# A fused adaLN block on eight cores: VectorE's side work placed one operation at a time, K and V taken out by VectorE alone, two additions moved into accumulating transfers

## The edit

The order of VectorE's side work comes from a small model in the program (`step_times`, `side_steps`): a list for each head (`SIDE`), and each operation is put at the first step at which it is estimated to fit ahead of the next eviction. Statistics, centring and scaling are separate operations. `VALUES` becomes empty: ScalarE evicts no K and V. The addition of beta to x and the addition of the bias row to h become transfers that accumulate in SBUF; the bias row is made once by units R, and the matmul that added it to each output projection goes, but for tile 0. M 3, 4 and 5 move to the heads 4, 6 and 10. LayerNorm of the new x of tiles 0 to 3 is deferred to heads 11 to 13 and reads the tile back from DRAM. Eleven instead of twelve tiles are gated in head 14. SyncE's transfers are reordered, `h2` has two buffers.

```diff
-GATED = 12
+GATED = 11
...
-        u += [("V", 0, 1), ("V", 0, 2), ("V", 0, 3), ("Q", 0, 2), ("Q", 0, 3)]
+        u += [("V", 0, 2), ("V", 0, 1), ("V", 0, 3), ("Q", 0, 2), ("Q", 0, 3)]
...
             if h == 2:
-                u += [("M", 3, 0), ("M", 3, 1)]
+                u = [("R", 0, 0), ("R", 0, 1)] + u
+            if h == 4:
+                u = [("M", 3, 0), ("M", 3, 1)] + u
+            if h == 6:
+                u = [("M", 4, 0), ("M", 4, 1)] + u
+            if h == 10:
+                u += [("M", 5, 0), ("M", 5, 1)]
         else:
             u += [("K", g, 2), ("K", g, 3)] + [("V", g, j) for j in range(4)]
-            if h == 3:
-                u += [("M", 4, 0), ("M", 4, 1)]
     if h == 14:
-        u += [("G", 0, 0), ("M", 5, 0), ("M", 5, 1), ("O", 13, 0), ("O", 13, 1)]
+        u += [("G", 0, 0), ("O", 13, 0), ("O", 13, 1)]
...
-SUMS = ([(0, s) for s in (13, 15, 17, 27, 29, 31)] + [(1, s) for s in (4, 6, 26, 28, 30)]
-        + [(2, s) for s in (2, 7, 9, 11, 13, 18, 20, 22, 26, 28)] + [(3, s) for s in (7, 9, 13)]
-        + [(4, 17), (4, 24)] + [(h, 24) for h in range(5, 11)])
+DEFERRED = 4
+TURNS = list(range(DEFERRED, 10)) + [0, 1, 10, 2, 3, 11] + list(range(12, NT))
...
+def side_steps():
...
+    for n in range(NSTEP):
+        free = max(free, CLOCK[n]) + due[n]
+        nxt = next((m for m in range(n + 1, NSTEP) if due[m] > 0.0), NSTEP)
+        while left:
+            h, p = left[0]
...
+            cost = COST.get(p[0], 1.35)
+            if n < soon or free + cost > CLOCK[nxt] + SLACK:
+                break
+            at[p] = n
+            free += cost
+            left.pop(0)
...
-VALUES = [u for u in ORDER if u[0] in "KV" and u[1] in (1, 2) or u in (("K", 3, 0), ("K", 3, 1))]
+VALUES = []
...
     def x_and_beta(q, t):
-        if t < NT - 1:
-            q.wait_ge(sem["exp_done"], STEPS * (t + 1) + 28)
+        if t == 0:
+            q.wait_ge(sem["gamga_done"], 1)
+        if 2 <= t < 12:
+            q.wait_ge(sem["exp_done"], STEPS * (t + 1) + 16)
         q.wait_ge(sem["xr_in%d" % (t % 2)], 16 * (t // 2 + 1))
-        q.tensor_tensor(xr[t % 2][:, :], xr[t % 2][:, :], BETGA[:, :], ALU.add
-                        ).then_inc(sem["xrb_done"])
+        q.dma_start(xr[t % 2][:, :], BETGA[:, :], accum_op=ALU.add
+                    ).then_inc(sem["xrb_in%d" % (t % 2)], 16)
+
+    def bias_row(q, t):
...
+        if t >= 2:
+            q.wait_ge(sem["exp_done"], min(STEPS * (t + 1) + 6, NSTEP))
+        q.dma_start(hb[t % 6][:, :], bob[:, :], accum_op=ALU.add
+                    ).then_inc(sem["hbo_in%d" % (t % 2)], 16)
...
-            q.matmul(out, sel[:, :], cols(borow, j, 512), start=False, stop=True
+            if g == 0:
+                q.matmul(out, sel[:, :], cols(borow, j, 512), start=False, stop=True
+                         ).then_inc(sem["unit_done"])
+                yield
+        if kind == "R":
+            q.matmul(out, sel[:, :], cols(borow, j, 512), start=True, stop=True
                      ).then_inc(sem["unit_done"])
...
         if kind == "O":
+            if g > 0:
+                q.wait_ge(sem["hbo_in%d" % (g % 2)], 16 * ((g + 1) // 2))
             q.tensor_tensor(cols(pre[g % 2], j, 512), ps, cols(hb[g % 6], j, 512), ALU.add
                             ).then_inc(sem["unit_free"])
...
+    def new_stat(q, t):
+        if t < DEFERRED:
+            q.wait_ge(sem["x_in%d" % (t % 2)], 16 * (NT // 2 + t // 2 + 1))
+        q.drain()
+        moments(q, lane_of(t), newest(t)).then_inc(sem["ln3_stat"])
...
-            if h == 1 and s in (19, 22):
-                clamp_ga(q, s // 22)
...
-            if h >= 2 and s == 1:
-                chain_a(q, h - 2)
-            if h >= 2 and s == (12 if h == 4 else 4):
-                chain_b(q, h - 2)
...
+            for what, t in (p for p in AT if AT[p] == n):
+                if what == "sum":
+                    accumulate(q, t)
...
+                if what == "pre_stat":
+                    pre_stat(q, t)
+                if what == "pre_centre":
+                    pre_centre(q, t)
```

More of the change, by code:

```diff
@@ L117, with step_times @@
 QUOTA, ENDS = pace()
-SUMS = ([(0, s) for s in (13, 15, 17, 27, 29, 31)] + [(1, s) for s in (4, 6, 26, 28, 30)]
-        + [(2, s) for s in (2, 7, 9, 11, 13, 18, 20, 22, 26, 28)] + [(3, s) for s in (7, 9, 13)]
-        + [(4, 17), (4, 24)] + [(h, 24) for h in range(5, 11)])
+UNIT_US = {"T": 0.44, "C": 0.44, "Q": 1.74, "K": 1.74, "V": 1.73, "O": 1.73, "B": 1.73, "M": 1.05,
+           "R": 0.22, "E": 1.73, "G": 2.5}
+def step_times():
+    blocks = [1.15] * BLOCKS * NT
+    for k in range(len(FIRST), len(ORDER)):
+        u = ORDER[k]
+        first = ENDS[k - 1] + 1 if k > len(FIRST) else 0
+        for m in range(first, ENDS[k] + 1):
+            blocks[m] += UNIT_US[u[0]] / (ENDS[k] + 1 - first)
+    clock = [0.0]
+    for n in range(NSTEP + 8):
+        clock.append(clock[-1] + max(1.95, blocks[min(n // 2, BLOCKS * NT - 1)]) / 2)
+    return clock
@@ new lines, with side_lists @@
+CLOCK = step_times()
+DEFERRED = 4
+TURNS = list(range(DEFERRED, 10)) + [0, 1, 10, 2, 3, 11] + list(range(12, NT))
+def side_lists():
+    side = {h: [] for h in range(NT)}
+    side[1] = [("stat", 4), ("stat", 5), ("centre", 4), ("scale", 4), ("clamp", 0), ("spread", 0),
+               ("centre", 5), ("scale", 5), ("clamp", 1), ("spread", 1), ("sum", 24), ("sum", 25)]
+    side[2] = [("pre_stat", 0), ("sum", 26), ("pre_centre", 0), ("pre_scale", 0), ("sum", 27),
+               ("sum", 28), ("stat", 6), ("stat", 7), ("sum", 29)]
+    side[3] = [("pre_stat", 1), ("sum", 30), ("pre_centre", 1), ("pre_scale", 1), ("centre", 6),
+               ("scale", 6), ("centre", 7), ("scale", 7), ("sum", 31), ("sum", 32)]
+    for h in range(4, NT):
+        t = h - 2
+        g = h // 2 + 2
+        work = [("pre_stat", t), ("pre_centre", t), ("pre_scale", t)]
+        if h == 14:
+            work = [("pre_stat", t), ("gate_max", 0), ("pre_centre", t), ("pre_scale", t),
+                    ("gate_sum", 0), ("gate_keep", 0), ("gate_part", 0)]
+        more = {4: (33, 34, 35, 36), 5: (37, 38, 39), 6: (40, 41), 7: (42, 43), 8: (44, 45), 9: (46, 47)}
+        if h in (12, 13):
+            a = h - 11
+            work = [("new_stat", a), ("pre_stat", t), ("new_centre", a), ("new_scale", a),
+                    ("pre_centre", t), ("pre_scale", t)]
+            if h == 13:
+                work.append(("new_stat", 3))
+            work.append(("new_stat", t))
+            if h == 13:
+                work += [("new_centre", 3), ("new_scale", 3)]
+            work += [("new_centre", t), ("new_scale", t)]
+        if g <= LAST and h % 2 == 1:
+            work += [(w, i) for i in (2 * g, 2 * g + 1) for w in ("centre", "scale")]
+        if t >= DEFERRED and h not in (12, 13):
+            work += [("new_stat", t), ("new_centre", t), ("new_scale", t)]
+            if h == 11:
+                work += [("new_stat", 0), ("new_centre", 0), ("new_scale", 0)]
+        work += [("sum", k) for k in more.get(h, ())]
+        if g <= LAST and h % 2 == 0:
+            work += [("stat", 2 * g), ("stat", 2 * g + 1)]
+        side[h] = work
+    return side
@@ new lines @@
+SIDE = side_lists()
+COST = {"stat": 1.6, "pre_stat": 1.6, "new_stat": 1.6, "clamp": 2.2, "spread": 1.5,
+        "gate_max": 0.8, "gate_sum": 1.2, "gate_keep": 1.3, "gate_part": 1.3}
+EVICT = {"Q": 0.8, "K": 0.8, "C": 0.8, "T": 0.8, "M": 0.8, "R": 0.8, "B": 0.8, "V": 0.8, "O": 0.8,
+         "E": 0.9, "G": 0.5}
+LAG = {"centre": ("stat", 6), "pre_scale": ("pre_stat", 6), "new_scale": ("new_stat", 6),
+       "gate_sum": ("gate_max", 4)}
+SLACK = 0.3
+AFTER = {}
+VALUES = []
+HEAD0 = {("stat", 2): 1, ("stat", 3): 1, ("centre", 2): 5, ("scale", 2): 5, ("centre", 3): 9,
+         ("scale", 3): 9, ("sum", 16): 13, ("sum", 17): 15, ("sum", 18): 17, ("sum", 19): 21,
+         ("sum", 20): 23, ("sum", 21): 27, ("sum", 22): 29, ("sum", 23): 31}
@@ new lines, in side_steps @@
+def side_steps():
+    due = [0.0] * (NSTEP + 1)
+    for k in range(len(FIRST), len(ORDER)):
+        u = ORDER[k]
+        if u not in VALUES:
+            due[2 * ENDS[k] + 2] += 2.2 if u[:2] == ("M", 5) else EVICT[u[0]] + (1.0 if u[0] == "Q" and u[2] % 2 == 1 else 0.0)
+    for n in range(8, NSTEP, 8):
+        due[n] += 0.8
+    at, free = dict(HEAD0), 0.0
+    left = [(h, p) for h in range(NT) for p in SIDE[h]]
+    for n in range(NSTEP):
[3 more added lines that the diff above has]
+            h, p = left[0]
+            soon = STEPS * h + (2 if p[0] == "pre_stat" else 0)
+            soon = max(soon, AFTER.get(p, 0))
+            if p[0] in LAG:
+                what, lag = LAG[p[0]]
+                lag += 2 if p[0] == "new_scale" and p[1] < DEFERRED else 0
+                soon = max(soon, at[what, p[1] | 1 if what == "stat" else p[1]] + lag)
+            if p[0] in ("clamp", "spread"):
+                soon = max(soon, 2 * ENDS[UNIT["M", 2, 1]] + 3)
+            if p[0] == "gate_max":
```

(139 more changed lines are left out.)

186 lines of the change are left out of this document (96 added, 90 removed).

## The computation

```python
mod = (silu(c) @ wmod).reshape(8, 6, 1, -1)
sa, ca, ga, sb, cb, gb = (mod[:, k] for k in range(6))
ga = (2 * (ga >= 0) - 1) * maximum(abs(ga), 0.25)      # gb likewise
h = layernorm(x) * (1 + ca) + sa
Q, K, V = h @ wq + bq, h @ wk + bk, h @ wv + bv        # reshaped (not transposed) to 16 x 2048 x 64
ctx = softmax(Q @ K.T / 8) @ V
out = ctx @ wo + bo + h
x = x + ga * (layernorm(out) * gamma + beta)
h = layernorm(x) * (1 + cb) + sb
g = softmax(h @ gate_w + gate_b)
w = g * (g >= 0.1)
w = w / sum(w)
x = x + gb * sum_e w[:, e] * (h @ expert_w[e] + expert_b[e])
```

## Where the time went without the edit

| what | value |
|---|---|
| time, median of 3 runs | 1085.61 us (1084.9 to 1103.58) |
| profiled execution, its own time | 1083.71 us |
| span of the profiled core (slowest of 8: 1078.1 to 1082.2) | 1082.2 us |
| PE busy | 1016.5 us (94%) |
| DVE busy | 650.2 us (60%) |
| ACT busy | 522.1 us (48%) |
| POOL busy | 100.3 us (9%) |
| granted TensorE clock, mean of each core | 0.987 to 0.992 |
| exponentials, first and last start | 61.6 us, 638.9 us |

### Its profile

One profiled execution on the slowest core, in us unless ns is written; L12 is line 12 of the kernel. 1 busy time (PEld: TensorE's weight loads), 2 busy tenths in 40 slices (PEclk: granted clock), 3 DMA queues, 4 the chain that ended last, 5 costly groups with the idle time before them and its releaser, 6 DMA issues.

```text
span 1082.2 us, 22466 instructions; the slowest of 8 cores (1078.1 to 1082.2 us)
## 1 busy us (share of the span) xinstructions
PE 1016.5 (94%) x9028; PEld 512.4 (47%) x9028; DVE 650.2 (60%) x830; ACT 522.1 (48%) x630; POOL 100.3 (9%) x138
## 2 busy tenths in 40 slices
PE   0769998999999999999998999999999999999998
PEld 0345645445555455655544444444444444444443
DVE  5536676666765667656446458435653334847976
ACT  1127977899999999999997960000000000000000
POOL 1200102101011110000121121011010100000000
PEclk9789999999999999999999999999999999999999
DMA  8996845453242522403266555555022222010033
GB/s 250 200 185 221 159 135 157 128 114 84 80 112 76 118 70 73 105 31 80 54 115 123 83 92 108 165 78 78 1 39 39 35 44 78 1 63 15 1 156 155
DMA packets 84232, 105.63 MB, mean 98 GB/s; under 512 B 51969, under 2 KB 58113, under 8 KB 84130
## 3 DMA queue, kind: packets, MB, share of 16 engines
q0 software_dynamic: 23312, 42.03, 21.1%
q1 hardware_dynamic: 57698, 62.15, 20.4%
q10 hardware_dynamic: 3120, 0.01, 0.2%
HBM read 101.90 MB, written 16.78 MB: 110 GB/s over the span
## 4 chain that ended last, share of the span: by engine, by line
PE 85%; DMA 6%; DVE 3%; DVEq 3%; issue 1%; ACT 1%; POOL 1%; ACTq 0%; SPq 0%; POOLq 0%
PE P L740 39%; PE P L680 12%; PE P L661 11%; PE P L587 9%; PE P L598 5%; PE P L619 5%; DMA wv_sb<-wv 4%; DMA mod<-wmod 2%; PE P L630 2%; ACT PT L515 1%; DVE mod L806 1%; DVEq L922 1%; PE P L623 1%; DVEq L905 1%; PE P L555 0%
## 5 line engine op out<-in xcount | busy, mean ns | idle before, releaser
L515 ACT ACTIVATE PT<-P 128x1024 bf16<-128x1024 f32 x512 | 492.1, 1025 | 66.1 <-PE P L663 56.8
L1123 DVE SCALAR_TENSOR_TENSOR facc<-P,wgate,facc 128x1024 bf16<-128x1024 f32 x88 | 113.0, 1284 | 139.2 <-PE P L740 137.9
L680 PEld LDWEIGHTS P<-Vt,PT 128*128 128x128 bf16 x4096 | 140.1, 98 | 116.6 <-issue 116.3
L680 PE MATMUL P<-Vt,PT 128*128 128x65 bf16 x4096 | 170.7, 195 | 7.3 <-DVE ct L906 6.6
L740 PE MATMUL P<-wv_sb,h2T 128*128 128x512 bf16 x512 | 112.1, 379 | 0.0
L740 PE MATMUL P<-wk_sb,h2T 128*128 128x512 bf16 x512 | 111.3, 379 | 0.0
L740 PE MATMUL P<-wo_sb,h2T 128*128 128x512 bf16 x512 | 110.8, 379 | 0.0
L740 PE MATMUL P<-wq_sb,h2T 128*128 128x512 bf16 x432 | 94.2, 379 | 0.0
L661 PE MATMUL P<-Qn,Kt 64*128 64x512 bf16 x256 | 82.8, 385 | 2.0 <-DVE Qx L877 1.9
L663 PE MATMUL P<-Qx,Kt 64*128 64x512 bf16 x256 | 82.9, 385 | 0.0
L661 PE MATMUL P<-Qx,Kt 64*128 64x512 bf16 x256 | 82.2, 381 | 0.6 <-ACT PT L515 0.6
(11 more groups left out here) (147 smaller groups left out, 911.3 us busy)
## 6 DMA issues: line engine op xcount, KB each, us to landing
mod<-wmod POOLq DMA_DIRECT2D x32, 512.0 KB, 4.9
xin<-x SPq DMA_DIRECT2D x16, 512.0 KB, 5.2
mod<-wmod SPq DMA_DIRECT2D x16, 512.0 KB, 10.0
xr<-x SPq DMA_DIRECT2D x16, 512.0 KB, 4.6
xnew<-xr SPq DMA_DIRECT2D x16, 512.0 KB, 2.6
wq_sb<-ew POOLq DMA_DIRECT2D x16, 256.0 KB, 6.2
wk_sb<-ew POOLq DMA_DIRECT2D x16, 256.0 KB, 6.0
wv_sb<-ew POOLq DMA_DIRECT2D x16, 256.0 KB, 6.2
```

The lines of the kernel that those rows point to most:

```text
L515: q.activation(PT[n % 4][:, :], S[n % 3][:, :], AF.Exp, bias=-3.0, scale=0.125).then_inc(sem["exp_done"])
L680: mm = q.matmul(pv3[:, b, :], cols(PT[n % 4], 4 * i + b, 128), v4[:, h % 4, 2 * p + i, :], start=(p == 0 and i == 0 and b == 0), stop=(p = ...
L1123: q.scalar_tensor_tensor(acc, ps[:, :], w, acc, ALU.mult, ALU.add).then_inc(sem["job_free"])
```

## Measured

New time over old: 0.9901, so faster.

The changed kernel took 1075.26 us (median of 4 runs), the kernel before 1085.77 us in the same rounds: a ratio of 0.9901, 95% interval 0.9879 to 0.9924, so 10.5 us faster. A ratio compares only executions in which no die of four cores ran slower at a lower clock, so it is not the quotient of the two medians. The profiled execution took 1073.68 us, with a span of 1072.1 us on its slowest core (1064.4 to 1072.1 over the eight).

The account below looks back on a forecast made before the run. In the attention stage ScalarE's exponentials were taken to set the pace as long as TensorE's filler and VectorE's side work keep up; 9 + 5 + 3 - 3 = 14 us, from 1085.6 to about 1071 us, range 1060 to 1084 us.

Parts of the forecast that it names:

- First term: From 146 to 216 us, heads 2 and 3: side work put singly and mod units moved give back 9 of 12 us.
- Second term: Head 14 loses its two mod units with their sign chain and a twelfth of its gate work: 5 of 7 us.
- Third term: ScalarE gives up 8.5 and 5.0 us of K and V evictions; it ends last only in heads 3 to 5: 3 us.
- Fourth term: Mod units add 2.2 us more in heads 4, 6 and 10, of which about 1 us each shows: minus 3.
- slow case: Late accumulating transfers, or VectorE waits blocking evictions: 1.5 us in each of 14 heads, gain lost, about 1107 us.
- The end of head 1 stays overfull: At the end of head 1 some 4 us of the first stretch's loss were expected to remain.
- the dropped bias matmuls: Worth 0.22 us each, 6 us in all, but most stand in heads that ScalarE limits; nothing counted.

## Review

### Why the prediction was nearly right in its sum and wrong in its terms

A head means here the stretch of its 32 exponentials, and its time is the median of eight cores. A unit is a piece of TensorE's filler work between the exponentials' matmuls; mod units broadcast a modulation row. The kernel took 1075.26 us against 1085.77 us (0.9901, interval 0.9879 to 0.9924). Forecast were 1071 us, 1060 to 1084 us, and no move over 2% as the likeliest case. The forecast sum was +9 +5 +3 -3 = 14 us; 10.5 us came.

**The main cause** of the gain is the single placement of VectorE's side work, the LayerNorm operations and modulation sums that it does between evictions: one operation at a step, or two where they fit. With that work put back into clumps in heads 2 to 9 (up to four operations together at the fixed steps of the kernel before, whether they fit ahead of the next eviction or not), and all else as changed, the kernel took 1088.6 us, 1.0054 of the kernel before: 1.5% or 16 us more than with single placement. The clumps lengthened heads 2, 3, 4, 5, 6 and 8 by 3.1, 2.9, 3.0, 3.7, 1.1 and 1.5 us. VectorE works in program order, and all filler units share one PSUM bank. In one such place four side operations of 1.3 us stood ahead of one eviction; they stopped TensorE, then the scores behind it, then ScalarE. TensorE's waits for VectorE's evictions in heads 2 to 5 were over 10 us in clumps, 0.3 us singly and 7.0 us in the kernel before. After the worst stall of the kernel before, 16 matmuls took 3.53 us instead of 1.75 us, at a granted clock of 0.57.

Two limits belong to this. The six heads add up to 15 us. Of these only the 6.0 us of heads 2 and 3 are gain over the kernel before; heads 4 to 8 took 166.7 us before and 167.0 us changed, and there the single placement keeps free the modulation work that the change moves in. And with the clumps and the modulation work both back, the kernel took 1083.83 us, 0.9998 of the kernel before: on the slowest core, which is the time, the whole gain is gone (the medians of the heads add up to 5 us less than before, against 13 us for the changed kernel). Single placement with the modulation work at its old place was not run, so what moving it adds in the time is open.

**First term, 9 us back from heads 2 and 3 by single placement and two pairs of mod units moved.** The direction, the mechanism and nearly the size were right. The heads gave 14.3 us (41.7 and 39.1 to 34.6 and 31.9 us). Of it 6.0 us are the placement, and 4.4 us are modulation work moved away (with it back, besides the clumps, the heads took 39.3 and 37.6 us): 10.4 us for what the term named, if the second figure, measured in clumps, holds singly too. A further 2.7 us came from ScalarE without K and V, as the kernel in which ScalarE evicts them again shows (35.7 and 33.5 us). The rest, 1.2 us if the parts add up, stays open; the LayerNorm of the new x of tiles 0 and 1 left heads 2 and 3, and GpSimd's addition left the chain.

**Second term, 5 us from head 14 because its mod units go.** The head gave 7.0 us, but the reason given was wrong. With the units back in head 14, that head took 2.4 us more and head 10 took 3.1 us less, and the kernel took 1071.67 us, no slower. The lasting part was the placement of the tile and gate work: in clumps again, the head took 39.0 instead of 35.8 us.

**Third term, 3 us from ScalarE's K and V evictions.** The size was right: with them given back, 3.4 us over heads 2 to 4; the ratio, 0.9920, is 2 us more, and the intervals overlap. The heads were named wrongly, 3 to 5: 2.7 of the 3.4 us fell in heads 2 and 3.

**Fourth term, minus 3 us for mod units in heads 4, 6 and 10.** This is the step that failed. It took 2.2 us of matmuls for each pair and let half hide behind ScalarE. The runs say otherwise: head 6 went from 32.8 to 34.8 us, head 10 from 32.8 to 36.1 us, and taking the pair out of head 10 gave 3.1 us back. Head 4 took 35.2 us with its pair and four modulation sums singly, and 32.4 us without both, in clumps. The hiding place was not there, as the trace of the kernel before already says for such heads of 32.8 us (length, busy of PE, PEld, DVE, ACT, POOL, then the granted clock, DMA share and GB/s): TensorE is busy throughout, as far as the profile can model it, and ScalarE is not.

```profile
360.00:400.00 40.00, 40.00 (x528) 23.12 (x528) 27.58 (x45) 38.38 (x46) 4.14 (x3) 1.00 0.40 99
```

A unit shows nearly whole there. The pair of head 10 cost more than its matmuls, since each of its evictions is two operations of VectorE before the bank is free, and TensorE waited for both:

```profile
PE P L749 <- DVE u L1010: 0.7, 1, 0.7
PE P L813 <- DVE u L1010: 0.7, 1, 0.7
```

**Not in the sum: the deferred LayerNorm of tiles 0 to 3.** The prediction had it only as its slow case, 1.5 us in each of 14 heads. It hit one head: head 12 went from 32.8 to 37.0 us. With the two read-back transfers issued ahead of the transposes in SyncE's program it fell to 34.8 us, since VectorE had stood 2.3 us at the statistics of a tile that had not landed, and TensorE 2.4 us for the chunk behind them. The accumulating transfers, the other half of that case, took 5.6 us from issue to landing and appear in none of the waits that VectorE had for transfers. What else head 12 lost was not taken apart.

**The end of head 1 stays overfull.** Right: head 1 went from 43.1 to 42.1 us.

By heads, the gains are 25.8 us and the losses 13.0 us on the median core, and the slowest core, which is the time, gained 10.5 us; the forecast had 17 and 3 us. Of the losses 2.9 us lie in the start and head 0, where six kernels with the same program up to there took 0.5 to 4.4 us less than this one, so they may be chance. The forecast's gains and its losses were both too small, and the two errors largely cancel: that the time came so near to the forecast is in good part luck.

What the dropped bias matmuls are worth was not run. Nothing was counted for them; heads 5 and 15 fell by 0.9 us each and head 9 by 0.5 us, which could be theirs.

### What to carry to other kernels

Where one engine evicts for another in program order, look at where its side work stands and not only at how much of it there is: put single operations between evictions, each short enough for the gap. Heads that took 32.5 to 32.8 us with clumps and one modulation sum took up to 3.7 us more in the same clumps than singly once more sums stood among them. Work moved into a stretch in which TensorE is busy throughout is to be charged nearly whole, and a gain from moving it away is real only if the place it goes to has room. When work is deferred, the transfer that feeds it goes ahead of everything in its queue that waits for something later.

### What was not expected of the hardware

An addition on GpSimd and an operation of VectorE with two inputs in SBUF held each other up where they overlapped, and the one that began later paid. In the kernel before, GpSimd's addition of beta ran from 163.44 to 165.59 us, and a centring that VectorE began at 164.01 us took 2.67 us; the other 15 of its kind took 1.28 us:

```profile
L918 DVE SCALAR_TENSOR_TENSOR u<-pre,mv,GAMGA x16: 1283/1284/2666, 164.0 to 661.9; 128x1024 f32<-128x1024 bf16 x16
```

It is the same 2.67 us on all eight cores, and only this centring overlapped an addition. In a later head VectorE began a modulation sum first, which took its usual 1.28 us, and the addition, begun half a microsecond later, took 2.78 us instead of 2.12:

```profile
299.75 1.28 DVE L806 SCALAR_TENSOR_TENSOR mod<-mod,s_col,mod 128x1024 f32<-128x1024 f32 x1
...
300.24 2.78 POOL L404 TENSOR_TENSOR xr<-xr,BETGA 128x1024 f32<-128x1024 f32 x1 [29.49 <-ACT PT L515]
```

Evictions of VectorE from PSUM beside an addition took their usual 0.69 us. With the addition as a transfer all 16 centrings take 1.28 to 1.29 us:

```profile
L1118 DVE SCALAR_TENSOR_TENSOR u<-pre,mv,GAMGA x16: 1283/1285/1286, 175.8 to 651.9; 128x1024 f32<-128x1024 bf16 x16
```

This is read from overlaps in the traces; no run took it alone, and what the addition's move gave in the time is open.

The second was how a stall varies between cores. With the clumps, head 2 took 37.6 or 37.7 us on five cores and 39.1 to 40.9 us on three. On the slowest, TensorE was busy for 2.78 us of 6, and then had a granted clock of 0.50, the level of 1.2 GHz, through the next 4 us:

```profile
160.00:166.00 6.00, 2.78 (x41) 1.44 (x41) 4.87 (x7) 4.81 (x7) 0.56 (x1) 0.93 0.89 184
166.00:170.00 4.00, 3.91 (x20) 2.33 (x20) 0.42 (x1) 0.00 (x0) 0.85 (x1) 0.50 1.00 364
```

On a core where the head took 37.7 us its mean clock through the head was 1.00. The three cores were also the ones with the longest spans, 1085.5 to 1087.0 us against 1076.1 to 1081.9 us on the others. The metric is the slowest core, so a stall that the clock answers on three cores of eight counts in full.
